# Position-value products of the second attention: one bank turned by VectorE in place of a store to DRAM and a load back

### What does this kernel compute?

```python
# second attention, B = S = 64, F = 128, H = 16 heads, DK = 8
attn = softmax(where(m, neg, scores)); attn = where(m, 0, attn)     # b h t s
x = einsum('bhts,bhsd->bhtd', attn, v)
x = x + einsum('bhts,tsd->bhtd', attn, pos_v)     # the products of this change
x = x.transpose(0, 2, 1, 3).reshape(b, -1, F) @ Wo.T + bo
```

### What was edited?

All 128 position products write into one bank. The product of token t = 32(g mod 2) + k, batch half g // 2, takes the 32 columns of `p_t` of that batch half over all four tiles and writes to the partition strip g, with its 16 result columns 32 elements apart. VectorE's transposition of 32 by 32 blocks then lays tokens on partitions in `pv`, and `weigh` adds this with a strided view. The two copies by ScalarE, `pv_dram`, `pv_in` and their DMAs are gone. `sum_values(1)` and `sum_values(2)` now stand before the position products, which wait for all four tiles, and `sum_values(3)` after them.

```diff
-    pos_sums = (m.ps[5], m.ps[1])
+    pos_sums = m.ps[5]
...
-        for u in range(PAIRS):
-            rows = slice(32 * u, 32 * (u + 1))
-            if u == 0:
-                sp.wait_ge(sm.pv_out, 1)
-                for g in range(4):
-                    sp.dma_start(saved_sums(0, g), m.pv[group(g), cols(0, 256)]).then_inc(sm.pv_saved[0], 16)
-            sp.wait_ge(sm.pv_saved[u], 64)
-            for c in range(2):
-                sp.dma_start(m.pv_in[c * S:(c + 1) * S, cols(u, 16), :], m.pv_dram[rows].rearrange("(n c) t e -> c t n e", c=2)[c]).then_inc(sm.pv_back[u], 16)
...
-            dve.wait_ge(sm.pv_back[u], 32)
+            att = m.att[:, tiles, :].rearrange("p i (n q d) -> p (i n) q d", q=2, d=DH1)
+            pv = m.pv[:, :].rearrange("p (q d n) -> p n q d", q=2, d=DH1)[:, cols(u, HT * NH1 // 2)]
+            step.link(dve.tensor_tensor(att, av[:, :, 0:DH1].rearrange("p (n q) d -> p n q d", q=2), pv, ALU.add))
             att = m.att[:, tiles, :].rearrange("p i (h d) -> p (i h) d", d=DH1)
-            pv = m.pv_in[:, cols(u, 16), :].rearrange("p n (q d) -> p (n q) d", d=DH1)
-            step.link(dve.tensor_tensor(att, av[:, :, 0:DH1], pv, ALU.add))
...
+        dve.wait_ge(sm.pv_done, 1)
+        step.link(dve.transpose(m.pv[:, :], pos_sums))
         for u in range(PAIRS):
             weigh(u)
...
-        def pos_out(u):
-            act.wait_ge(sm.pv_done, u + 1)
-            act.copy(m.pv[:, cols(u, 256)], pos_sums[u][:, 0:256]).then_inc(sm.pv_out, 1)
...
-        sums_out(0)
-        pos_out(0)
-        pos_out(1)
-        act.wait_ge(sm.pv_out, 2)
-        for g in range(4):
-            act.dma_start(saved_sums(1, g), m.pv[group(g), cols(1, 256)]).then_inc(sm.pv_saved[1], 16)
-        for j in range(1, GROUP):
+        for j in range(GROUP):
             sums_out(j)
...
-        def sum_pos(u, steps):
-
-            p = m.p_t[:, cols(u, HT), :].rearrange("p i (n t) -> p (i n) t", t=S)
-            pe.wait_ge(sm.pt_out, HT * (u + 1))
-            if u == PAIRS - 1:
-                pe.wait_ge(sm.pt_half, 1)
-            for k in steps:
+        def sum_pos():
+
+            p = m.p_t[:, :, :].rearrange("p i (n t) -> p (i n) t", t=P)
+            sums = pos_sums.rearrange("p (e k) -> p k e", k=32)
+            pe.wait_ge(sm.pt_out, GROUP)
+            pe.wait_ge(sm.pt_half, 1)
+            for k in range(32):
                 for g in range(4):
-                    t = 16 * g + k
-                    ins = pe.matmul(pos_sums[u][group(g), cols(k, 2 * DH1)], p[:, :, t], m.pos_v[:, t, :], start=True, stop=True)
-            if steps[-1] == 15:
-                ins.then_inc(sm.pv_done, 1)
+                    t = 32 * (g % 2) + k
+                    ins = pe.matmul(sums[group(g), k, :], p[:, :, 32 * g + k], m.pos_v[:, t, :], start=True, stop=True)
+            ins.then_inc(sm.pv_done, 1)
...
         turn(2)
+        sum_values(1)
+        turn(3)
+        sum_values(2)
         pe.wait_ge(m.pos_loaded, 32)
-        sum_pos(0, range(0, 8))
-        turn(3)
-        sum_pos(0, range(8, 16))
-        sum_pos(1, range(16))
-        for j in range(1, GROUP):
-            sum_values(j)
+        sum_pos()
+        sum_values(3)
```

More of the change, by code:

```diff
@@ L1154, in group @@
         return slice(32 * r, 32 * (r + 1))
-    def saved_sums(u, g):
-        return m.pv_dram[32 * u:32 * (u + 1), cols(g, 16)].rearrange("n t e -> n (t e)")
     def rel_tokens(n):
@@ L1883, in build @@
             m.rl = counted("l1_rel", "done", out=4)
-            m.a1 = counted("l1_att", "added", "pv_out", "v_out", "w1_low", "w2_high", "w2_low", "biases", "masked", "pt_half", "strips",
+            m.a1 = counted("l1_att", "added",  "v_out", "w1_low", "w2_high", "w2_low", "biases", "masked", "pt_half", "strips",
                            "scored", "av_done", "exped", "maxed", "shifted", "av_out", "small",
-                           "att_turned", "att_done", "wo_done", "p_turned", "pv_done", "pt_out", "att_out", pv_back=2, pv_saved=2)
+                           "att_turned", "att_done", "wo_done", "p_turned", "pv_done", "pt_out", "att_out")
             m.mask_in_sem = sems("l1_mask", "loaded").loaded
@@ L1935, in build @@
                 m.QT = sl("QT", [P, OWN * P])
-                m.pv_dram = nc.dram_tensor("pv_dram", (S, S, 2 * DH1), F32, kind="Internal").ap()
                 m.q_rest, m.q_parts = sl("q_rest", [P, 512]), sl("q_parts", [P, 3, 512], BF16)
@@ L1943, in build @@
                 m.av = sl("av", [P, OWN, NH1 * (DH1 + 1)])
-                m.pv, m.pv_in = sl("pv", [P, 512]), sl("pv_in", [P, 32, 2 * DH1])
+                m.pv = sl("pv", [P, 512])
                 m.row_sum = sl("row_sum", [P, GROUP * NH1])
```

### What did one profiled run look like?

How to read it: one execution, slowest core, us unless ns; L and a number is a source line. 1 busy time by engine, 2 the same in 40 slices (tenths; PEclk the granted TensorE clock), 3 DMA queues, 4 the chain that set the end, 5 groups by cost and what they waited for, 6 DMA issues and landing times. The chain is left out here.

```text
span 309.7 us, 5565 instructions; the slowest of 8 cores (307.5 to 309.7 us)
## 1 busy us (share of the span) xinstructions
PE 231.6 (75%) x1968; PEld 172.9 (56%) x1968; DVE 223.4 (72%) x541; ACT 167.1 (54%) x337; POOL 112.0 (36%) x152
## 2 busy tenths in 40 slices
PE   0499894579999999201676528789998369999996
PEld 0499892356777776200322105268797238888875
DVE  5699876976788788786399988662761364797782
ACT  2138792025565878542898639446271026866740
POOL 9784013310365863633855300096700000012211
PEclk9999999999999999955598855985997576999999
DMA  5889990400000000001469536200003100620001
GB/s 126 255 213 154 137 256 30 96 12 0 2 2 0 2 3 1 0 0 37 50 181 328 75 53 75 32 2 2 0 2 55 20 1 0 185 92 0 1 0 34
DMA packets 40663, 19.47 MB, mean 63 GB/s; under 512 B 28820, under 2 KB 37116, under 8 KB 40332
## 3 DMA queue, kind: packets, MB, share of 16 engines
q1 hardware_dynamic: 40156, 18.99, 28.6%
q10 hardware_dynamic: 480, 0.13, 0.2%
HBM read 17.99 MB, written 1.13 MB: 62 GB/s over the span
## 5 line engine op out<-in xcount | busy, mean ns | idle before, releaser
L602 PE MATMUL banks<-q_masked,k_pad 128*128 128x256 f32 x128 | 39.3, 435 | 0.0
L1581 POOL TENSOR_TENSOR KT<-KT,stage_xt 128x512 f32<-128x512 f32 x6 | 7.8, 1295 | 73.4 <-DVE stage_xt L1610 73.4
L706 ACT ACTIVATE decay<-banks 128x512 f32<-128x512 f32 x32 | 19.0, 597 | 25.7 <-PE banks L609 25.4
L422 DVE TENSOR_TENSOR c_t<-banks,decay 128x512 f32<-128x512 f32 x32 | 21.9, 689 | 10.1 <-ACT decay L706 8.6
L1659 ACT ACTIVATE W_raw<-banks,b_cols 128x512 f32<-128x512 f32 x32 | 21.1, 686 | 10.4 <-PE banks L1681 9.5
L602 PEld LDWEIGHTS banks<-q_masked,k_pad 128*128 128x128 f32 x128 | 24.1, 207 | 4.0 <-issue 0.3
L619 PEld LDWEIGHTS banks<-values,c_t 128*64 128x64 f32 x512 | 17.9, 140 | 14.1 <-DVE c_t L422 9.6
L254 POOL TENSOR_TENSOR values<-C,value_mean 64x1024 f32<-64x1024 f32 x8 | 15.5, 1936 | 28.3 <-DVE value_mean L327 27.7
L573 PE MATMUL banks<-gate_w,C 128*128 128x16 f32 x64 | 14.5, 372 | 12.1 <-DMA C<-in_ctx_t_dram 12.1
L619 PE MATMUL banks<-values,c_t 128*64 128x34 f32 x512 | 21.5, 229 | 0.6 <-DVE c_t L422 0.6
L573 PEld LDWEIGHTS banks<-gate_w,C 128*128 128x128 f32 x64 | 14.3, 332 | 12.2 <-issue 10.7
(11 more groups left out here) (336 smaller groups left out, 627.2 us busy)
## 6 DMA issues: line engine op xcount, KB each, us to landing
X<-in_x_dram SPq DMA_DIRECT2D x4, 512.0 KB, 9.4
C<-in_ctx_t_dram SPq DMA_DIRECT2D x4, 512.0 KB, 10.3
k_pad<-in_ctx_t_dram SPq DMA_DIRECT2D x4, 512.0 KB, 10.7
C<-in_ctx_v_dram SPq DMA_DIRECT2D x4, 512.0 KB, 8.9
W_raw<-in_W_dram SPq DMA_DIRECT2D x1, 2048.0 KB, 12.5
C<-weight_dram SPq DMA_DIRECT2D x2, 1024.0 KB, 7.6
pos_right<-pos_dram SPq DMA_DIRECT2D x12, 64.0 KB
CT<-in_ctx_t_dram SPq DMA_DIRECT2D x1, 256.0 KB, 3.7
```

The costliest lines, as they stand in the source:

```text
L422: dve.tensor_tensor(m.c_t[z][:, :], banks[n % SCORE_BANKS], m.decay[n % len(m.decay)][:, :], ALU.mult).then_inc(sm.weighed, 1)
L602: ins = pe.matmul(banks[n % SCORE_BANKS].rearrange("p (k c s) -> p k c s", k=MASKS, c=2)[:, :, c, :], m.k_pad[:, 2 * n + c].rearrange("p r ...
L706: act.activation(m.decay[n % len(m.decay)][:, :], banks[4 + n % 2], ACT.Exp).then_inc(sm.exped, 1)
```

### How fast was the old version?

| | |
|---|---|
| median of 3 runs | 312.19 us (311.41 to 313.08) |
| profiled execution, its time | 312.75 us |
| its span, slowest core | 309.7 us |
| busy: PE, DVE, ACT, POOL | 231.6, 223.4, 167.1, 112.0 us |
| on the chain that ended last: PE, DVE, DMA, ACT | 29%, 6%, 2%, 1% of the span |

### What happened to the run time?

The edit saved 1.0% of the run time.

The kernel after takes 309.11 us (median of 4 runs, 307.92 to 310.66), the kernel before 312.63 us with a fourth run added (311.41 to 314.22). The ratio is 0.9898, 95% interval 0.9857 to 0.9939: about 3.2 us faster by the ratio, 3.5 us by the medians.

What follows compares the result with a forecast made beforehand. Bound by a TensorE, DRAM, VectorE chain: products from 232.4 us take 4.2 us plus perhaps 1.1, transposition 0.7, weighings 3.4, ending 240.8 to 241.9 against 245.87 us. Saving 4 to 5 us gives 307.7 us, range 305.3 to 310.2.

Steps and rivals of the forecast that it cites:

- the main mechanism: Between the last position product and the addition for tiles 2 and 3: the 9.3 us detour through DRAM is removed.
- The 4 to 5 us: Saving at the last multiplication: it ends at 240.8 to 241.9 us against 245.87 us before.
- the addition: VectorE's addition of the position sums in each weighing: 0.44 us.
- That everything saved lies on the path: After TensorE's value sums only a 0.7 us turn follows, nothing else holds the end; all 4 to 5 us count.
- the moved work: Position products wait for all four turned tiles and value sums of tiles 1 and 2 (1.1 us each), starting at 232.4 us.
- The pace of the products: Position products on TensorE: 256 records at about 16.5 ns each, 4.2 us.
- strongest way to the other side: Strided result columns and weights add 4.2 us to products, low clock lasts about 1 us longer: nothing gained, 313 us.
- The pause of TensorE: Among the position products: perhaps the old gap of 1.1 us again, so they end at 236.6 to 237.7 us.
- The weighings: Both follow the transposition one behind the other on VectorE, 1.7 us each with gaps, 3.4 us in all.
- The transposition: VectorE's added transposition of one 128x512 float32 bank after the products: 0.7 us, estimated from a copy's 0.69 us.
- The clock: Granted clock 0.50 from 237 to 250 and 254 to 260 us; shift of one or two us either way, taken as zero.

### Why was the prediction right, and which term of it was off?

**The forecast.** It said 307.7 us, 305.3 to 310.2, faster with a chance of 0.90. The time is 309.11 us, and the ratio to the kernel before is 0.9898 (0.9857 to 0.9939). The direction and the main mechanism held, but the forecast had 4.5 us saved and 3.2 us were: two terms of the sum were too small. The 4 to 5 us were also counted on one core. There the second multiplication started 15.20 us after the start of the last tile's turn, where the median of the eight cores was 14.47 us; on that core 3.5 us were saved, by the median 2.8.

**The main cause.** The position sums went from TensorE's bank by a copy, a store to DRAM and a load back into VectorE's addition, and the end of that trip released the addition. From the last position product to the second multiplication it took 9.2 us before (14.47 less 5.28, medians of the cores) and takes 4.1 us now, with one transposition of 0.72 us in its place. With the trip alone left out of the kernel before, it took 308.75 us against 311.80, a ratio of 0.9895 and so as much as the whole change gained. There the end is set by the value sums of three tiles, which stand behind the position products (96 records in 4.45 us, most of them at a granted clock of 0.50), so that the two gains are equal is a coincidence; that the trip set the end is not. The two transfers on the chain before, start, length and what:

```profile
237.94 2.88 DMA pv_dram<-pv
...
241.45 3.45 DMA pv_in<-pv_dram
```

The Trainium skill, DMA: Bandwidth & Descriptors, section Anatomy of one DMA, puts about 2 us of fixed cost on a DMA of GpSimd's path, most of it the wait for the write's receipt. No run here shows that share or that path, but these two transfers, one behind the other and issued by the queues of ScalarE and SyncE, took 2.88 us for a store of 32 KB and 3.45 us for a load of 64 KB.

**That everything saved lies on the path.** This step held. But 5.1 us saved behind the products became 2.8 us, because the last product ends 2.3 us later (7.56 against 5.28 us from the turn of the last tile). The prediction had counted the moved work: a value sum of 1.04 us and a quarter of the products, 1.03 us, that used to run ahead of that turn. With TensorE's new order alone, and the trip kept, the kernel took 314.05 us against 311.80, a ratio of 1.0067, 2.1 us slower: this is what the change pays.

**The pace of the products: the step that failed.** The prediction took the old pace, 16.5 ns a record, 4.2 us for 256. They took 20.9 ns by the same kind of row, 5.1 us without the pause (3.18 and 1.90), at a granted clock of 1.00. As its strongest way to the other side the prediction named that the strided result columns and weights would double the products' time. Each record did take a quarter longer, but not for that reason: with result columns and weight columns both back at their old distances the products still took 20.7 ns, and with both new distances kept and only the old order of tokens restored they took 16.2 ns, 4.1 us in all (2.52 and 1.57). In the old order the four strips of a step take four different tokens, 16 apart; in the new one they take tokens k and 32 + k, each twice, for the two batch halves. Whether it is the shared position values, or the new offsets between the position values or the weights of neighbouring strips (32 tokens in place of 16), was not separated. The Trainium skill, PSUM — Partial Sum Buffer, section Specifications, says that any pattern in PSUM that is not contiguous slows matmuls significantly. The run with the old order of tokens doesn't agree for this shape: 16 float32 result columns 128 bytes apart ran at 16.2 ns a record, as side by side before. The measurement decides.

**The pause of TensorE.** The forecast allowed none or 1.1 us among the products; it was 0.2 to 0.5 us on the eight cores. With the old order of tokens restored it was 0.8 to 1.4 us, so the pause gave back most of the slower pace: the last product ended at 7.24 us with the old order and at 7.56 us with the new one. The forecast had 6.35 to 7.45 us (its 236.6 to 237.7 us, less the turn's start at 230.25), and the cores measured 7.4 to 7.8. That a pace missed by a quarter moved the end by only 0.3 us is luck, as the prediction had not counted on a pause that shrinks. What causes the pause stays open.

**The weighings.** Both together were forecast at 3.4 us and measured 3.7 (241.06 to 244.76 us). The term that was mis-sized is the addition: 0.44 us became 0.60 us, twice. Its shape is the same, but one source is now read with 32 elements between neighbours. That this costs it is likely and not shown, as no run changed it alone. The transposition was sized right, 0.72 us against an estimate of 0.7.

**The clock.** The prediction took a shift of the stretches at the low clock as zero with a spread, and so it was. The granted clock fell to 0.50 about 10 us after the start of the last tile's turn (the late core 7 of the kernel after), where it had been about 7 us (core 1 before). Yet the stretch from the second multiplication to the router's logits took 9.16 us against 9.06, and the rest 55.0 against 55.3.

### What carries over to other kernels?

When a detour is taken off a chain, add up the work that has to move with it from the same starting point: here 5.1 us were saved behind the products and 2.3 us spent in front of them. Before a rewritten loop is costed at the old loop's pace, compare not only the sizes and distances within one product but which operands neighbouring strips take one behind the other. And a faster loop is worth less than it looks when a pause inside it takes up the slack: the old order of tokens shortened the products by 1.0 us of work and their end by only 0.3 us.

### What did the runs show of the hardware that was not expected?

- Small float32 matmuls (128 rows, 32 weight columns, 16 moving columns) over the four strips run at 16.2 to 16.6 ns a record when the strips take four different tokens, and at 20.7 to 21.3 ns when two strips at a time take the same one and neighbouring strips are 32 tokens apart and not 16, at a granted clock of 1.00 in both. The distance of the result columns in PSUM (16 columns, side by side or 32 elements apart) and of the weight columns in SBUF (64 or 128 elements apart) made no difference.
- TensorE pauses behind the 164th record of the new loop, with nothing in the profile that it waits for. The pause was 0.21 to 0.54 us at 20.9 ns a record and 0.78 to 1.42 us at 16.2 ns, and ended 5.7 us after the turn's start in both (medians of eight cores). On one core each of two kernels with other distances there was no pause.
- VectorE's transposition of a whole 128x512 float32 bank of PSUM took 0.72 us, as a plain copy of the same shape out of PSUM did (0.69 us).
- VectorE's addition of 128x256 float32 went from 0.43 to 0.60 us in the kernel in which one SBUF source has 32 elements between neighbours; that this is the cause is not shown apart from the rest of the change.
